# Last attention of a decoder: later batches projected fourteen slots sooner and their packed operands sent unit by unit

## The diff under test

Batches 2 and 3 are projected at slots LX_AT + 12 and LX_AT + 28. Their pieces leave in four sendings of six, at LX_AT + 14, 18, 22 and 26 (batch 3: 30, 34, 38 and 42), each once the four heads that held that unit's place have had their second product. Semaphores count by unit, and a unit's first head waits for its own six pieces. For batches 0 and 1 the slots of the sendings stay as they were. The split of the next batch still waits for all 24 pieces of the batch ahead of it.

```diff
 def cross_in_at(b):
-    return L1_AT + PAIRS * b + 18 if b < 2 else LX_AT + HEADS * (b - 2) + 26
+    return L1_AT + PAIRS * b + 18 if b < 2 else LX_AT + HEADS * (b - 2) + 12
...
-        packed_in, key_ones_in, packed_cleared = per_batch_sem("packed_in"), sem("key_ones_in"), sem("packed_cleared")
+        packed_in, key_ones_in, packed_cleared = [sem(f"packed_in{u}") for u in range(4)], sem("key_ones_in"), sem("packed_cleared")
...
 # TensorE, head_products
-                        if n % HEADS == 0:
-                            pe.wait_ge(packed_in[s % NB], 16 * 24)
+                        if k == 0:
+                            pe.wait_ge(packed_in[U_ % 4], 16 * 6 * (s % NB + 1))
...
 # ScalarE, cross_in (VectorE's likewise, with dve)
                     if b >= 1:
-                        act.wait_ge(packed_in[b - 1], 16 * 24)
+                        for u in range(4):
+                            act.wait_ge(packed_in[u], 16 * 6 * b)
...
 # SyncE
                 def cross_in(b):
                     s = LX * NB + b
-                    yield 1
-                    wait_emptied(sp, ("kq", s))
-                    if b >= 2:
-                        sp.wait_ge(head_scores, STACK_HEADS + HEADS * (b - 1))
                     for u in range(4):
+                        yield 1 + u if b < 2 else 2 + 4 * u
+                        wait_emptied(sp, ("kq", s))
+                        if b >= 2:
+                            sp.wait_ge(head_scores, STACK_HEADS + HEADS * (b - 2) + UNIT * (u + 1))
                         for packed, parts in ((LK[b % 2], ("k_lo", "k_hi", "k_hi")), (LQ[b % 2], ("q_hi", "q_hi", "q_lo"))):
                             for j, part in enumerate(parts):
                                 sp.dma_start(packed[j:P:4, u, :].bitcast(fp32), compact[part][HD * u:HD * u + HD, :])\
-                                    .then_inc(packed_in[b], 16)
-                        yield 2 + u
+                                    .then_inc(packed_in[u], 16)
```

More of the change, by code:

```diff
@@ L1383, in cross_in @@
                     if b >= 1:
-                        dve.wait_ge(packed_in[b - 1], 16 * 24)
+                        for u in range(4):
+                            dve.wait_ge(packed_in[u], 16 * 6 * b)
                     for n, side in enumerate(("k", "q")):
```

## The computation

```python
# x: (4, 256, 128), ctx_512: (4, 256, 64)
x = layernorm(x + L0_attn(x))                       # linear attention
x = layernorm(x + L0_xattn(x, ctx_512))             # a1: on itself, a2: on the context
x = layernorm(x + L0_ffn(x))                        # 16 experts, all computed, 4 weighted
x = layernorm(x + L1_attn(x))                       # causal, 16 heads of 64
x = layernorm(x + L1_xattn(x, ctx_512, ctx_512))    # the last attention
x = layernorm(x + L1_ffn(x))                        # 8 experts, top 2, capacity 40

def L1_xattn(q, k, v):
    qh, kh, vh = heads(q @ Wq + bq), heads(k @ Wk + bk), heads(v @ Wv + bv)
    a = softmax(einsum('bhqd,bhkd->bhqk', qh, kh) * 8 ** -0.5)
    return concat(einsum('bhqk,bhkd->bhqd', a, vh)) @ Wo + bo
```

## Baseline

| | before |
|---|---|
| time, median of three | 838.56 us |
| the profiled execution's own time | 844.62 us |
| span of the profile | 842.8 us |
| TensorE busy | 737.0 us (87%) |
| VectorE busy | 493.7 us (59%) |
| ScalarE busy | 413.1 us (49%) |
| GpSimd busy | 289.5 us (34%) |
| chain that ended last: TensorE | 59% |
| chain that ended last: SyncE's queue | 5% |
| line 1737, the sending of packed pieces, in the chain | 3% |

### Profiler output for the unedited kernel

How to read it: one execution, slowest core, us unless ns; L and a number is a source line. 1 busy time by engine, 2 the same in 40 slices (tenths; PEclk the granted TensorE clock), 3 DMA queues, 4 the chain that set the end, 5 groups by cost and what they waited for, 6 DMA issues and landing times.

```text
span 842.8 us, 16149 instructions
## 1 busy us (share of the span) xinstructions
PE 737.0 (87%) x5744; PEld 545.4 (65%) x5744; DVE 493.7 (59%) x1309; ACT 413.1 (49%) x1047; POOL 289.5 (34%) x398
## 2 busy tenths in 40 slices
PE   4568879899898998999999989898988678899987
PEld 2345556576664665799898967676764344667666
DVE  3467886887876587444544365444557456384642
ACT  2215447656565477754544477565645434254311
POOL 0014454565554365310000064333425434153300
PEclk8669989999997799999999999999996566699988
DMA  7454263543626173000000000000105101000000
GB/s 229 114 116 99 57 156 90 116 95 74 141 51 178 40 203 116 1 1 1 1 1 1 1 2 2 2 20 20 30 12 200 30 9 33 7 2 8 8 7 7
DMA packets 25175, 48.10 MB, mean 57 GB/s; under 512 B 7265, under 2 KB 14193, under 8 KB 25097
## 3 DMA queue, kind: packets, MB, share of 16 engines
q1 hardware_dynamic: 24376, 45.66, 21.0%
q10 hardware_dynamic: 720, 1.41, 0.5%
HBM read 17.49 MB, written 0.52 MB: 21 GB/s over the span
## 4 chain that ended last, share of the span: by engine, by line
PE 59%; DVE 14%; issue 9%; ACT 7%; SPq 5%; DMA 3%; POOL 3%; ACTq 0%; POOLq 0%; DVEq 0%
PE G L516 8%; PE SC L767 7%; PE SC L754 6%; PE SC L697 5%; PE G L558 4%; SPq L1737 3%; PE SO L740 3%; PE SC L789 3%; PE G L866 3%; DVE shift_cols L1464 3%; PE SC L673 2%; PE G L521 2%; PE SO L821 2%; ACT causal_probs L1079 2%; PE G L580 2%
## 5 line engine op out<-in xcount | busy, mean ns | idle before, releaser
L1094 ACT ACTIVATE exps<-SC 128x512 f32<-128x512 f32 x192 | 114.1, 596 | 127.0 <-PE SC L697 126.6
L1464 DVE TENSOR_REDUCE shift_cols<-SC 128x2 f32<-128x512 f32 x192 | 129.6, 684 | 56.5 <-PE SC L673 55.5
L1543 POOL TENSOR_TENSOR rstd<-variance,consts 128x2 f32<-128x2 f32 (+1 forms) x48 | 37.1, 774 | 293.4 <-DVE variance L1158 290.4
L1612 POOL TENSOR_TENSOR VB<-exps 128x256 f32<-128x256 f32 x128 | 94.5, 744 | 77.0 <-ACT exps L1094 76.3
L1068 ACT ACTIVATE hidden<-SC,cols 128x256 f32<-128x256 f32 x128 | 53.4, 470 | 64.6 <-PE SC L754 64.4
L1634 POOL TENSOR_TENSOR causal_probs<-causal_probs,inverse 128x256 f32<-128x256 f32 x64 | 51.5, 826 | 69.9 <-DVE inverse L1477 69.9
L673 PE MATMUL SC<-stacked_k,stacked_q 96*128 96x256 f32 x256 | 57.8, 313 | 18.0 <-DVE shift_cols L1464 13.8
L1079 ACT ACTIVATE causal_probs<-SC,negmax 128x128 f32<-128x128 f32 (+1 forms) x128 | 52.1, 422 | 38.2 <-DVE negmax L1472 38.2
L1498 DVE SCALAR_TENSOR_TENSOR R<-SC,small,R 128x128 f32<-128x128 f32 x128 | 39.0, 346 | 53.1 <-PE SC L767 52.5
L767 PEld LDWEIGHTS SC<-ffn_w,hidden 128*128 128x128 f32 x512 | 66.0, 192 | 5.3 <-issue 1.8
L697 PE MATMUL SC<-stacked_q,stacked_k 100*128 100x256 f32 x256 | 66.5, 343 | 3.3 <-DMA stacked_q<-shift_rows 1.7
(11 more groups left out here) (244 smaller groups left out, 1520.1 us busy)
## 6 DMA issues: line engine op xcount, KB each, us to landing
stacked_k<-k_hi SPq DMA_DIRECT2D x64, 128.0 KB, 2.3
stacked_q<-q_hi SPq DMA_DIRECT2D x64, 128.0 KB, 2.4
ffn_w<-in_ffn_w SPq DMA_DIRECT2D x16, 512.0 KB, 4.5
stacked_k<-k_lo SPq DMA_DIRECT2D x32, 128.0 KB, 2.3
stacked_q<-q_lo SPq DMA_DIRECT2D x32, 128.0 KB, 2.4
packed_k<-U SPq DMA_DIRECT2D x48, 32.0 KB, 1.9
packed_q<-YN SPq DMA_DIRECT2D x48, 32.0 KB, 1.9
a_weights<-in_a_li SPq DMA_DIRECT2D x3, 256.0 KB, 7.2
```

The source lines that it names most:

```text
L1094: fn(exps[:, n % EXPS, :, :].rearrange("p t q -> p (t q)"), SC[1][:, n % 2, :, :].rearrange("p t q -> p (t q)"), ACT.Exp, scale=ATTENTIONS ...
L1464: v.tensor_reduce(shift_cols[:, n // UNIT % 4, :, n % UNIT], SC[0][:, n % 2, :, :], axis=AX.X, op=ALU.max, negate=True).then_inc(head_max, 1)
L1612: v.tensor_tensor(kept[n % EXPS].rearrange("p t q -> p (t q)"), exps[:, n % EXPS, 0, :], exps[:, n % EXPS, 1, :], ALU.add).then_inc(kept_r ...
```

## On the chip

Change in run time: -2.6%.

The changed kernel takes 815.7 us, the median of ten runs (812.49 to 821.77), against 838.5 us for the kernel before in ten runs beside it (829.58 to 849.68). The ratio is 0.9742 with a 95% interval of 0.9706 to 0.9778: faster by 2.6%, or 21.6 us, the interval being 18.6 to 24.7 us.

What follows compares the result with a forecast made beforehand. The prediction took TensorE to set the pace where the change acts, its one large wait there being for packed pieces. 838.56 - 15.6 for both waits + 0.6 come back gave about 823.5 us, 816 to 831 in 8 cases of 10.

Steps and rivals of the forecast that it cites:

- Both waits vanish, minus 15.6 us: Ahead of the first heads of the third and fourth batch, TensorE's waits for packed pieces, 9.7 and 5.9 us, should go.
- They vanish because the string starts fourteen slots, some 31 us, sooner: Split and sendings of the third and fourth batch start fourteen slots sooner, at 2.2 us a slot: twice the string.
- six pieces take 3.6 us to start and 1.9 to land: SyncE's sending of one unit's pieces: estimated time to start and land, against 18 slots until they are read.
- The fourth batch's split waits 2 to 3 us, of which TensorE feels 0 to 1.5: At slot 28 ScalarE and VectorE stand 2 to 3 us for the third batch's last pieces; TensorE feels 0 to 1.5.
- the 0.6 us allowed for it: Amount added back in the forecast sum, where TensorE was to feel 0 to 1.5 us of the fourth batch's split waiting.
- TensorE is busy throughout behind the stage, so the gain reaches the end: Behind the stage TensorE was taken to be always busy, so the gain should reach the kernel's end.
- The forecast of 823.5 us, with a gain of 15.0: Whole kernel: 838.56 - 15.6 + 0.6, about 823.5 us; faster by over 0.5% given 0.91.
- The clock may stay at the lower level behind the fourth batch, about 845 us: Strongest way to slower: low TensorE clock through 47 us of work behind the fourth batch; slower by over 0.5% given 0.04.

## Looking back

### Why the prediction was right, and which term was too small

The main cause: TensorE stood 15.6 us for the packed pieces of the third and fourth batch, because each batch's first head waited for all 24 pieces of a string that SyncE needs 15 us to start; now a unit's first head waits for its own six, and the standing is gone. With the waits by unit alone, at the old slots, the kernel took 815.35 us and had neither wait. The change gained 21.6 us (838.56 to 816.9 by the ratio 0.9742; the median is 815.7). 15.6 us of it are these waits. Another 6.0 us, read from the profiles, are a higher TensorE clock behind the second of them. That the two add up to just the measured gain is partly chance: in the pair of profiles the end of the kernel is 5.2 us shorter as well, and 6.4 us more are spent ahead of the third batch (2.2 us ahead of the last attention, 4.2 us in its first batch).

- *Both waits vanish, minus 15.6 us*: right. No wait for packed pieces is left on TensorE.
- *They vanish because the string starts fourteen slots, some 31 us, sooner*: only part of the reason, and the 31 us were too many for the third batch. Its first piece left 26.9 us after the stage's first head instead of 44.1, which is 17 us sooner: the 2.2 us a slot are those of the third batch's heads, while the sixteen slots ahead of them took 26.8 us in the changed kernel, 1.7 each. It was still enough for the 15 us of the string. The estimate that six pieces take 3.6 us to start and 1.9 to land was the one that decided. With the projection sooner but the string whole the kernel took 837.39 us in the median: ScalarE, splitting the fourth batch's operands, stood 10.9 us for the third's pieces, and TensorE 7.5 us behind it and 4.3 us for pieces.
- *The fourth batch's split waits 2 to 3 us, of which TensorE feels 0 to 1.5*: right. ScalarE waited 3.0 us; TensorE's list shows no wait that came of it, so the 0.6 us allowed for it was not needed.
- *TensorE is busy throughout behind the stage, so the gain reaches the end*: the gain did reach the end, but that reading was wrong. Behind the last attention TensorE was busy 46.09 of 57.8 us before.
- *The forecast of 823.5 us, with a gain of 15.0*: the sum is too small by its clock term, which it put at nothing. TensorE's clock was carried only as a way to lose, and the gain as the waits alone; the measured time lies at the lower edge of the stated range of 816 to 831. In the profile before, the clock stood at 0.94 in the 5.4 us of work ahead of the fourth batch's wait, TensorE then stood 5.9 us, and the next 13.6 us of work ran at 0.52; only then came 1.00 (length, busy us of PE, PEld, DVE, ACT and POOL, then the clock):

```profile
708.00:713.40 5.40, 5.14 (x34) 3.13 (x32) 2.81 (x5) 1.23 (x3) 2.48 (x4) 0.94 0.21 55
713.40:719.40 6.00, 0.12 (x2) 0.05 (x1) 0.00 (x0) 0.97 (x2) 0.72 (x1) 0.67 0.17 44
719.40:733.00 13.60, 13.60 (x72) 10.95 (x74) 4.69 (x12) 3.65 (x9) 2.83 (x4) 0.52 0.00 1
733.00:758.30 25.30, 24.58 (x262) 17.18 (x258) 19.53 (x54) 12.51 (x30) 12.85 (x17) 1.00 0.01 2
```

So the 5.9 us cost another 6.0: the fourth batch's stretch took 38.9 us, and 32.9 at a clock of 1.00 after the change. With that batch's wait alone put back into the changed kernel the stretch took 39.0 us and the kernel 831.7; with matmuls filling that same wait the stretch was 32.9 us again and the kernel 827.8, although the filling, 8.9 us, was longer than the wait. 838.56 - 15.6 - 6.0 is 817.0. Whether the filling worked by leaving no pause or by its density (matmuls of 128x128) is not separated.

- *The clock may stay at the lower level behind the fourth batch, about 845 us* (half of 47 us on top of 823.5 is rather 847): the clock was indeed what decided beyond the waits, but with the other sign: it was at the full level through that whole stretch.

The wait ahead of the third batch had no such price. The work on both sides of it ran mostly at the lower level anyway (0.55 and 0.66 before, 0.56 and 0.68 after), and with that batch alone awaited whole the kernel took 824.87 us, 9.5 more than the 815.35 without, for 9.8 us of wait. With the third batch projected and sent at its old slot instead, and the fourth at slot 36, the kernel took 839.97 us; its profile shows 15.3 us of waits, and the rest of that loss is not explained.

The Trainium skill, in "TensorE: Matmul & The Clock Gate", section "HAM oscillation — how this bites in real kernels", says that TensorE can be throttled again in a wait for a DMA, so that the matmuls behind it start cold. For the fourth batch the trace agrees (0.94, then 0.52 for 13.6 us); for the third no such price shows: there was little full clock to lose.

### What to carry to other kernels

When a consumer reads a transfer in parts, count the parts in semaphores of their own before moving the transfer earlier: here a string of 24 starts at 0.6 us each hurt only the one who waited for its end. And price a wait of TensorE by the granted clock on both its sides: in this kernel the wait with a full clock ahead and a low one behind cost itself and then 6 us of slower work, and the one with a low clock on both sides only itself.

### What had not been expected of the hardware

TensorE can be busy without a pause and still be granted the lower level: with the fourth batch's wait filled, the second stretch shows 24.80 of 24.80 us busy at 0.50:

```profile
641.30:666.10 24.80, 24.80 (x178) 11.53 (x174) 15.63 (x25) 13.66 (x32) 14.11 (x20) 0.50 0.37 117
```

The heads' matmuls there use 31 or 32 rows of the array. In that kernel's fourth stretch, where the expert layer's matmuls run between them, the clock was 1.00; that this is the reason was not tried.

The end of the kernel, behind the last attention, took 57.6 to 57.8 us at a clock of 0.87 or 0.88 in the profiles of five kernels (before, the third and the fourth put back, the fourth filled, sooner alone) and 52.6 to 54.1 us at 0.95 to 0.99 in three (the changed one, waits by unit, the third awaited whole). The code there is the same in all. What differs is the clock: in all eight profiles TensorE stands 2.0 us for the result `slot_of` of VectorE, and behind that wait the kernel before ran 13.0 us at 0.50, the changed one as long at 1.00. So a wait with the full clock ahead of it does not always have the price. The filled kernel lacks the wait ahead of the fourth batch and has the long end, so that wait is not what sets it; one profile of each kernel doesn't tell why the clock fell in some and not in others, and this is left open. It is not counted in the sum of 21.6 us: in the pair of profiles it stands against 2.2 us more ahead of the last attention and 4.2 us more in its first stretch.
